# Cross-attention: the next batch's keys in steps over four head groups, loaded into their row slots by DMA

## The chip, the cores and the metric

The kernel runs on one core of a Trainium2 chip. TensorE (PE) does matrix products and transposes into PSUM banks, with a queue of its own for loading weights (PEld); VectorE (DVE), ScalarE (ACT) and GpSimd (POOL) work on elements; SyncE (SP) issues DMA transfers. Each engine works through its own list of instructions in order, and engines wait for each other at semaphores. The metric is the time of one execution in microseconds (us).

## The reference

One decoder layer on x of 4 batches x 256 tokens x 256: self-attention, cross-attention to a context of 1601 tokens per batch, and a mixture of experts, each followed by a residual and a layer norm. The change lies in the cross-attention, which is (cut):

```python
b = x.shape[0]                        # 4 batches, 256 queries each
ctx_img, ctx_txt = context[:, :257], context[:, 257:]    # 257 + 1344 keys
q = rms_norm(x @ w_q.T + b_q, g_q)    # 16 heads of 16
k = rms_norm(ctx_txt @ w_k.T + b_k, g_k)
v = ctx_txt @ w_v.T + b_v
k_img = rms_norm(ctx_img @ w_k_img.T + b_k_img, g_k_img)
v_img = ctx_img @ w_v_img.T + b_v_img
img_x = attention(q, k_img, v_img)    # a softmax of its own
txt_x = attention(q, k, v, kv_mask)   # masked to the context's length
out = (txt_x + img_x) @ w_o.T + b_o
```

## The kernel before

Batches are worked through in turn. A batch's 16 heads form four groups of four (GH), its 1601 keys 13 tiles of at most 128 (K_TILES); tile 2 holds the last image key and the first text keys, so its values are weighted in two sets. To keep fp32 precision with bf16 products, a query and a key are each split into three bf16 parts, and six products of parts stand below each other: a key head fills six slots of 16 rows, then come rows for the query's maxima and the mask (kT, 128 rows x 16 heads x 1601).

For a group, `max_chunk` (L1535) first makes scores of queries by keys in 32 pieces (8 of 257 columns, 24 of 448) and VectorE takes each piece's maximum (`maximum`, L1863). The maxima go into rows of the query stack, are turned (L1552) and copied with the queries (`copy_queries`, L1888). Then, tile by tile, `scores` (L1568, four matmuls), ScalarE's exponentials (two of 512 columns), and `weigh_values` (L1588) run; at the end the outputs are turned (L1603) and normalized.

While a plain group (g = 0 to 2) runs through its 13 tiles, the maxima of the next group are woven between. The fourth group runs in a joint stage (`batch`, L1648) together with `key_step` for the next batch: each step projects one key tile (L1435), VectorE adds the bias (L1768), ScalarE squares (L2098), POOL takes the root (L2026 to L2032), VectorE scales (L1774), ScalarE writes the high part (L2106), VectorE the rest (L1787, L1790), POOL the low part (L2047), TensorE turns the stack of six slots, head by head (sixteen bf16 transposes, L1466), and ScalarE or VectorE copies it into kT (L2116, L1798). The queries of the next batch are projected, split and turned there too (L1496). Behind the steps come the last maxima, the values and the output projection (`project_out`, L1619; `turn_x2`, L1627). SP loads the next batch's context ctxT (L1406) and its length (L1403, L1410). The order on every engine is written out by hand in these loops.

Of the kernel before, what the change touches and what calls it, by code (L numbers as in the profile page):

```python
# [10 lines left out]
BF16 = mybir.dt.bfloat16  # L11
I32 = mybir.dt.int32
# [628 lines left out]
class Room:  # L641
# [3 lines left out]
    def __init__(self, nc, lo, hi):  # L645
        self.nc, self.at, self.hi = nc, lo, hi
# [558 lines left out]
def cross_attention_and_experts(nc, dram, keep, scratch, out):  # L1205
# [10 lines left out]
    LEAD = 4  # L1216
    NORM_CHUNK = 14
# [4 lines left out]
    N_EXTRA = 7  # L1222
    V_COLS = 32

    LAG_RSTD, LAG_KN, LAG_PARTS, LAG_TURN, LAG_COPY = 2, 3, 4, 5, 6
    KEY_STEPS = K_TILES + LAG_COPY
    DVE_TILES = (5, 8)
    TURN_Q = 6

    DELAY = 1  # L1230
    JOINT_STEPS = DELAY + KEY_STEPS
    S_OUT, S_ATTN = K_TILES + 2, K_TILES + 4
    S_LOGITS, S_COMB = 1, 9


    EARLY, EARLY_STEP, PER_STEP = 2 * UNITS, K_TILES - 2, 2
    I_PROJ, I_STATS, I_NORM, I_TURN = EARLY + 1, EARLY + 2, EARLY + 9, EARLY + 13
# [3 lines left out]
    with ExitStack() as ctx:  # L1241
# [9 lines left out]
        k_stack = sb("k_stack", [P, 3, XH, P], BF16)  # L1251
# [3 lines left out]
        kn = sb("kn", [P, 2, D])  # L1255
        k_rest = sb("k_rest", [P, 2, D])
# [13 lines left out]
        weighed = Room(nc, probs_base, nc.sbuf_base)  # L1270

# [10 lines left out]
        len_i = sb("len_i", [P, 1], I32)  # L1282
        len_f = sb("len_f", [P, 1])
        valid = sb("valid", [P, K_TILES])
        extra = sb("extra", [P, K_TILES, N_EXTRA], BF16)
# [5 lines left out]
        x1c = keep.view(12 * D, [QT, D])  # L1291
# [6 lines left out]
        q_rest = yq  # L1298
        qT = sb("qTx", [P, 2, GH, T], BF16)
        mx = sb("mx2", [P, QT, GH, 2])  # L1300
# [15 lines left out]

        score = [psum(f"xscore{i}", [P, 512]) for i in range(2)]
# [4 lines left out]
        gu_banks = ((wide[:, 0, :], wide[:, 1, :]), (outs[:, :, :].rearrange("p s t -> p (s t)"), turn))  # L1322
# [3 lines left out]
        wide_bf = [wide[:, i, :].bitcast(BF16) for i in range(4)]  # L1326

        consts_in, w_o_in = keep.consts_in, keep.w_o_in
        consts_set = sem("consts_set2")
        pool_set = sem("pool_set2")  # L1330
        stack_set = sem("stack_set2")
        ctx_in, w_in = keep.ctx_in, keep.w_in
        len_in = sem("len_in")
        mix_ready, len_ready, valid_ready, mask_ready = [sem(n) for n in ("mix_ready", "len_ready", "valid_ready", "mask_ready")]
        k_done, v_done, kb_ready, v_copied, ssq_done = [sem(n) for n in ("k_done", "v_done", "kb_ready", "v_copied", "ssq_done")]
        ms_ready, rstd_ready, rv_ready, kn_ready = [sem(n) for n in ("ms_ready", "rstd_ready", "rv_ready", "kn_ready")]
        hi_done, rest_ready, mid_ready, lo_ready = [sem(n) for n in ("hi_done", "rest_ready", "mid_ready", "lo_ready")]
        extra_done, kturn_done, kcopy_act, kcopy_dve = [sem(n) for n in ("extra_done", "kturn_done", "kcopy_act", "kcopy_dve")]
        vmix_ready = sem("vmix_ready")
        x1c_ready, xb_ready, x1T_done, x1T_copied = [sem(n) for n in ("x1c_ready", "xb_ready2", "x1T_done", "x1T_copied")]  # L1340
        qp_done, yq_ready, ssq_q_done, ms_q_ready = [sem(n) for n in ("qp_done", "yq_ready", "ssq_q_done", "ms_q_ready")]
        rstd_q_ready, qn_ready, q_hi, q_rest_ready = [sem(n) for n in ("rstd_q_ready", "qn_ready", "q_hi", "q_rest_ready")]
        q_mid, q_lo, q_zeroed, qturn_done, qT0_copied = [sem(n) for n in ("q_mid", "q_lo", "q_zeroed", "qturn_done", "qT0_copied")]
# [11 lines left out]

        def kind(t):

            return 0 if t < MIX else 2 if t == MIX else 1

        def by_dve(t, half):  # L1360

            return t < DVE_TILES[half]

        def copies(dve, t, half=0):

            return sum(by_dve(u, h) == dve for u in range(K_TILES) for h in range(2) if (u, h) < (t, half))

        N_COPIES = [copies(dve, K_TILES) for dve in (False, True)]

        def wait_copies(engine, b, t, half=0):  # L1370

            engine.wait_ge(kcopy_act, at(b, N_COPIES[0], copies(False, t, half)))
            engine.wait_ge(kcopy_dve, at(b, N_COPIES[1], copies(True, t, half)))

        V_EARLY = KEY_STEPS - K_TILES

        def v_bank(t):

            return wide[:, t % 2] if t < V_EARLY else score[t % 2]

        def late_values(i):

            t, odd = divmod(i - EARLY, 2)
            return range(V_EARLY + t, V_EARLY + t + 1) if not odd and V_EARLY + t < K_TILES else ()

        assert V_EARLY % 2 == 0 and K_TILES - V_EARLY <= (N_CH - EARLY) // 2

        def max_bank(g, i):

            return score[i % 2] if g == 0 and i < EARLY else wide[:, i % 4]  # L1390

        def early_chunks(step):

            first = (step - EARLY_STEP) * PER_STEP
            return range(max(first, 0), min(max(first + PER_STEP, 0), EARLY))

        N_C = 8
# [3 lines left out]
        @block.sync  # L1401
        def _(sp):
            sp.dma_start(len_i[:, :], dram["lens"][:, 0:1].partition_broadcast(P)).then_inc(len_in, 16)  # L1403
            for b in range(1, B):
                sp.wait_ge(v_done, at(b, K_TILES, 0))
                sp.dma_start(ctxT[:, :, :], dram["ctxT"][bass.ds(b, 1)].rearrange("a (k p) t -> p (a k) t", p=P))\  # L1406
                  .then_inc(ctx_in, 16)
                sp.wait_ge(len_ready, at(b, 1, 0))
                sp.sem_inc(keep.passed, 1)
                sp.dma_start(len_i[:, :], dram["lens"][:, bass.ds(b, 1)].partition_broadcast(P)).then_inc(len_in, 16)  # L1410
            b = B - 1
            sp.wait_ge(m_written, at(b, N_GROUPS, 1))
            sp.wait_ge(s_done, at(b, N_S, 1))
            sp.wait_ge(exp_done, at(b, N_S, 1))
            sp.wait_ge(vmix_ready, at(b, 1, 1))
            experts.sp_begin(sp)
            experts.sp_rest(sp)

        @block.tensor
        def _(pe):  # L1420
# [17 lines left out]
            def project_keys(b, t):  # L1438
                if t >= 2:
                    pe.wait_ge(kb_ready, at(b, K_TILES, t - 1))  # L1440
                else:
                    pe.wait_ge(mx_ready, at(b, N_GROUPS * N_CH, 0))
                project(b, t, 0, wide[:, t % 2])

            def project_values(b, t):
                if t == 0:
                    pe.wait_ge(kb_ready, at(b, K_TILES, K_TILES))
                elif t == V_EARLY:
                    pe.wait_ge(mx_ready, at(b, N_GROUPS * N_CH, EARLY))
                elif t >= 2:  # L1450
                    pe.wait_ge(v_copied, at(b, K_TILES, t - 1))
                project(b, t, 1, v_bank(t))

            def turn_keys(b, t):
                n = SIZE[t]
                pe.wait_ge(lo_ready, at(b, K_TILES, t + 1))
                pe.wait_ge(extra_done, at(b, K_TILES, t + 1))
                for half in range(2):
                    if t and by_dve(t - 1, half):
                        pe.wait_ge(kcopy_dve, at(b, N_COPIES[1], copies(True, t - 1, half) + 1))  # L1460
                    elif t:
# [904 lines left out]
```

## Time and profile before

| what | value |
|---|---|
| median of three runs | 1280.14 us (1279.7 to 1282.0) |
| time of the profiled execution | 1279.76 us |
| its span in the trace | 1277.7 us |
| busy over the span: TensorE, VectorE, ScalarE, POOL | 1171.1, 919.9, 645.2, 446.2 us |
| self-attention; cross-attention; experts | to 381, to about 990, to the end |

The busy times say which engine is fullest over the whole; a stage can have another limit, so the stage table and the chain of waits (the work that ended last, followed back) are read for the cross-attention alone.

### The profile page before, as it was taken

What the parts mean: (1) busy time and instruction counts of PE and PEld (TensorE: products, weight loads), DVE (VectorE), ACT (ScalarE), POOL (GpSimd) and SP (SyncE); (2) the same over time, 40 slices, a digit from 0 to 9 for tenths busy, and PEclk for the clock granted to TensorE, in tenths of its full rate; (3) what the DMA queues carried; (4) which work ended last, traced back from release to release, by engine and by line L of the source; (5) the groups of instructions that cost most, each with busy time, mean ns of one, the idle gap of its engine ahead of it and who ended that gap; (6) DMA issues with size and microseconds to landing.
All of it is one profiled execution on the core that took longest, in us unless ns stands there. A gap on an engine that the chain in (4) does not pass through costs nothing.

```text
span 1277.7 us, 22105 instructions
## 1 busy us (share of the span) xinstructions
PE 1171.1 (92%) x7948; PEld 747.2 (58%) x7948; DVE 919.9 (72%) x1820; ACT 645.2 (50%) x1541; POOL 446.2 (35%) x586
## 2 busy tenths in 40 slices
PE   5999999989877899898998989988999999999997
PEld 2555555555556644574446644566444788888885
DVE  4866867767728878586876777687785767777676
ACT  1641723724705566683666746675676333333331
POOL 4754655655615500260004400053000344334333
PEclk9999999999998999998999989999999999999999
DMA  8000000000100100001000010000102333333311
GB/s 339 10 9 1 9 9 1 17 1 9 39 1 2 52 2 1 1 2 53 1 1 2 2 52 1 2 1 1 41 1 67 121 112 115 105 104 115 115 58 45
DMA packets 24367, 51.79 MB, mean 41 GB/s; under 512 B 4168, under 2 KB 8202, under 8 KB 24140
## 3 DMA queue, kind: packets, MB, share of 16 engines
q1 hardware_dynamic: 21788, 40.72, 10.1%
q10 hardware_dynamic: 2480, 9.77, 1.9%
q8 instruction: 60, 0.98, 0.3%
q14 instruction: 39, 0.32, 0.1%
HBM read 49.16 MB, written 1.32 MB: 40 GB/s over the span
## 4 chain that ended last, share of the span: by engine, by line
PE 50%; DVE 8%; issue 6%; ACT 4%; POOL 2%; POOLq 0%; DVEq 0%; ACTq 0%
PE outs L1588 8%; PE xscore L1568 8%; PE wide L846 7%; PE wide L1535 5%; PE wide L872 4%; PE outs L846 3%; PE xturn L846 3%; PE xscore L872 3%; PE wide L1435 2%; ACT probs L2167 2%; PE wide L1466 2%; DVE mx_part L1863 2%; DVE mx L1863 1%; ACT kTx L2116 1%; DVE qTx L1888 1%
## 5 line engine op out<-in xcount | busy, mean ns | idle before, releaser
L2167 ACT ACTIVATE probs<-xscore 128x512 f32<-128x512 f32 (+1 forms) x416 | 225.2, 593 | 111.2 <-PE xscore L1568 110.6
L1863 DVE TENSOR_REDUCE mx_part<-wide 128x1 f32<-128x448 f32 x352 | 197.9, 616 | 23.1 <-PE wide L1535 22.2
L1113 POOL TENSOR_TENSOR act_w<-prod,mix_w 128x512 f32<-128x512 f32 x66 | 107.2, 1624 | 183.5 <-DVE prod L1017 183.5
L1568 PE MATMUL xscore<-qTx,kTx 128*128 128x256 bf16 (+1 forms) x832 | 138.4, 285 | 14.4 <-ACT probs L2167 6.7
L1588 PE MATMUL outs<-probs,v 128*32 128x256 f32 (+2 forms) x1792 | 145.8, 400 | 0.1
L598 ACT ACTIVATE probs<-score,negm 128x128 f32<-128x128 f32 (+1 forms) x256 | 104.3, 419 | 60.6 <-DVE negm L391 52.4
L1568 PEld LDWEIGHTS xscore<-qTx,kTx 128*128 128x128 bf16 (+1 forms) x832 | 64.7, 100 | 111.8 <-ACT probs L2167 77.5
L542 POOL TENSOR_TENSOR probs<-probs,rden 128x256 f32<-128x256 f32 (+1 forms) x128 | 103.8, 842 | 59.3 <-DVE rden L407 59.3
L513 POOL TENSOR_TENSOR y_sin<-hT,sin 128x256 f32<-128x256 f32 x80 | 93.1, 1185 | 75.8 <-DVE hT L434 75.0
L1535 PE MATMUL wide<-kTx,qT 128*128 128x448 bf16 (+1 forms) x448 | 108.1, 342 | 2.2 <-ACT v L2157 1.9
L846 PE MATMUL wide<-h_parts,w_parts 128*128 128x512 f32 x420 | 103.6, 394 | 0.5 <-DVE gated L1009 0.5
L414 DVE COPY probsT<-turn 128x768 f32<-128x768 f32 x64 | 60.2, 941 | 48.4 <-PE turn L276 48.4
L846 PEld LDWEIGHTS wide<-h_parts,w_parts 128*128 128x128 f32 x420 | 78.4, 188 | 19.2 <-issue 1.3
L1435 PE MATMUL wide<-w_kv,ctxT 128*128 128x256 f32 (+1 forms) x272 | 73.6, 396 | 5.8 <-DVEq L1741 5.8
L1588 PEld LDWEIGHTS outs<-probs,v 128*32 128x32 f32 (+2 forms) x1792 | 35.6, 109 | 67.7 <-issue 35.3
L1466 PE MATMUL wide<-ident_bf,k_stack 128*128 128x128 bf16 (+1 forms) x832 | 57.9, 225 | 18.8 <-POOL k_stack L2047 12.6
L1170 ACT ACTIVATE th<-wide 128x512 f32<-128x512 f32 x35 | 21.0, 599 | 100.7 <-PE wide L846 100.7
L2013 POOL MEMSET q_stack<- 128x192 bf16 x4 | 1.0, 258 | 202.2 <-PE xturn L1552 202.2
L391 DVE TENSOR_REDUCE negm<-score 128x2 f32<-128x256 f32 (+1 forms) x128 | 64.9, 547 | 7.7 <-PE score L264 7.6
L1009 DVE SCALAR_TENSOR_TENSOR gated<-th,wide 128x512 f32<-128x512 f32 x35 | 24.1, 688 | 61.3 <-ACT th L1170 61.3
L1466 PEld LDWEIGHTS wide<-ident_bf,k_stack 128*128 128x128 bf16 (+1 forms) x832 | 50.6, 102 | 28.4 <-POOL k_stack L2047 17.6
L1863 DVE TENSOR_REDUCE mx<-wide 128x1 f32<-128x257 f32 x96 | 36.2, 419 | 38.9 <-PE wide L1535 38.9
(199 smaller groups left out, 2325.7 us busy)
## 6 DMA issues: line engine op xcount, KB each, us to landing
mix_w<-mix_rows SPq DMA_DIRECT2D x66, 256.0 KB, 3.4
weights<-in_pairs SPq DMA_DIRECT2D x33, 384.0 KB, 3.1
ctxT<-in_ctxT SPq DMA_DIRECT2D x3, 1601.0 KB, 6.8
shared<-in_qkv_wT ACTq DMA_DIRECT2D x3, 1024.0 KB, 9.8
w_out<-in_out_wT ACTq DMA_DIRECT2D x1, 2048.0 KB, 19.1
ctxT<-in_ctxT ACTq DMA_DIRECT2D x1, 1601.0 KB, 20.7
b_qkv<-in_qkv_b ACTq DMA_DIRECT2D x3, 512.0 KB, 10.8
xT<-in_xT SPq DMA_DIRECT2D x4, 256.0 KB, 2.7
```

Source lines behind the costliest of these rows:

```text
L513: op = nc.gpsimd.tensor_tensor(y_sin[:, i % 3, :].rearrange("p (h d) -> p h d", d=DH)[:, :, lo:lo + DH // 2], y[:, i % 3, :].rearrange("p ...
L542: op = nc.gpsimd.tensor_tensor(p, p, rden[:, g % 3, q, two].unsqueeze(2).broadcast_to([P, HEADS_H, hi - lo]), ALU.mult)
L598: op = nc.scalar.activation(probs[:, h % PROB_SLOTS, side, lo:hi], score[:, h % 2, side, lo:hi], ACT.Exp, bias=negm[:, g % 3, q, m:m + 1], ...
L846: mm = nc.tensor.matmul(bank[:, :], self.w_parts[slot][:, w, lo:lo + P], self.h_parts[c][:, h, k, :], start=(k == 0 and i == 0), stop=(k = ...
L1113: self.nc.gpsimd.tensor_tensor(self.act_w[:, par, :], self.prod[:, par, :], self.mix[c][:, slot, :], ALU.mult)\
L1435: mm = nc.tensor.matmul(out[0:n, 0:D], keys, w, start=(i == 0), stop=(i == len(parts) - 1))
L1466: mm = nc.tensor.transpose(wide_bf[2 + half][:, e * P:e * P + n], k_stack[0:n, t % 3, 8 * half + e, :], ident_bf[0:n, 0:n])
L1535: nc.tensor.matmul(max_bank(g, i)[:, 0:cols], qT0[:, h, q * P:(q + 1) * P], kT[:, h, lo:lo + cols], start=True, stop=True).then_inc(wide_d ...
L1568: mm = nc.tensor.matmul(score[pair][0:n, e * T:(e + 1) * T], kT[:, g * GH + j, t * P:t * P + n], qT[:, g % 2, j, :], start=True, stop=True)
L1588: mm = nc.tensor.matmul(outs[32 * j:32 * j + V_COLS, side_, :], v1[0:rows, v_tile, g * GH + j, :], probs[0:rows, (slot + j // 2) % 6, j % ...
L1863: nc.vector.tensor_reduce(mx_part[:, q, e, c - 1:c] if c else mx[:, q, e, 0:1], max_bank(g, i)[:, 0:cols], AX_X, ALU.max).then_inc(mx_read ...
L2167: nc.scalar.activation(probs[0:n, m % 6, :, :].rearrange("p e t -> p (e t)"), score[pair][0:n, :], ACT.Exp).then_inc(exp_done, 1)
```

## The change

Only `cross_attention_and_experts` changes, with a few rows of constants from the host. The joint stage goes: all four groups run as quarters (`quarter`) of 13 tiles, 52 steps a batch, with the next group's maxima in each, and the next batch's keys are made in numbered steps (`prepare`): projections of a key tile at the steps of KEY_STEP, transposes at FILL_STEP, queries at X_STEP to TURN_Q_STEP, values in the last quarter.

POOL now scales the keys (in two operations). Two tiles at a time are turned as fp32, unsplit, by two transposes a tile into one PSUM bank (a fill; seven a batch). The split follows on the turned keys: high part on ScalarE, rest on VectorE, the two lower parts on POOL. Parts are stored to DRAM (`store_keys`, three transfers a fill), and six transfers a group (`load_keys`) bring them into the row slots of kT, 16 partitions each; group 0 is loaded in two pieces. The constant rows are loaded once, the mask row per group. The maxima use a ring of three banks instead of four, and one bank (`work`) serves the projections, fills and turns of a later batch. The first batch's keys are made ahead in a loop of their own.

```diff
-    LEAD = 4
...
+    LEAD = 3
+    RING = 3
...
+    KEY_STEP = (4, 5, 6, 8, 10, 11, 14, 16, 19, 21, 23, 25, 28)
+    FILL_STEP = (9, 13, 17, 22, 26, 30, 32)
+    X_STEP, Q_STEP = 15, 18
+    SPLIT_STEP = (22, 23, 40, 41)
+    TURN_Q_STEP = (31, 33, 44, 46)
+    WO_STEP, LN_STEP, X2_STEP = 7, 11, 14
+    T_OUT, T_ATTN, T_WRITE, T_TURN = 3, 5, 10, 11
...
+    FILLS = [range(t, min(t + 2, K_TILES)) for t in range(0, K_TILES, 2)]
+    N_F = len(FILLS)
+    FIRST_COLS = 2 * 3 * P
...
-            for b in range(1, B):
-                sp.wait_ge(v_done, at(b, K_TILES, 0))
-                sp.dma_start(ctxT[:, :, :], dram["ctxT"][bass.ds(b, 1)].rearrange("a (k p) t -> p (a k) t", p=P))\
-                  .then_inc(ctx_in, 16)
...
+            def store_keys(b, u):
+
+                n, lo = fill_cols(u), FILLS[u][0] * P
+                sp.wait_ge(part_step, at(b, 2 * N_F, 2 * u + 2))
+                for part in range(3):
+                    sp.dma_start(k_rows[b, part, :, lo:lo + n].rearrange("(d p) n -> p d n", p=P),
+                                 k_parts[:, (b * N_F + u) % 2, part, :, 0:n]).then_inc(k_stored[(b * N_F + u) % 2], 16)
...
+            def load_keys(b, g, lo, hi, done):
+
+                for slot, part in enumerate(PART_OF_SLOT):
+                    sp.dma_start(kT[slot * XD:(slot + 1) * XD, g * GH:(g + 1) * GH, lo:hi],
+                                 k_rows[b, part, g * GH * XD:(g + 1) * GH * XD, lo:hi].rearrange("(h d) n -> d h n", d=XD))\
+                      .then_inc(done, 16)
...
+            for b in range(B):
+                for u in range(3):
+                    store_keys(b, u)
+                if b == 0:
+                    sp.wait_ge(rows_in, 16)
+                else:
+                    sp.wait_ge(s_done, at(b - 1, N_S, 2 * K_TILES))
+                wait_stored(b * N_F + 3)
+                load_mask(b, 0, k_first_in)
+                load_keys(b, 0, 0, FIRST_COLS, k_first_in)
+                for u in range(3, N_F):
+                    store_keys(b, u)
+                wait_stored((b + 1) * N_F)
+                load_keys(b, 0, FIRST_COLS, L_ALL, k_in[0])
+                for g in range(1, N_GROUPS):
+                    if b:
+                        sp.wait_ge(s_done, at(b - 1, N_S, 2 * K_TILES * (g + 1)))
+                    load_mask(b, g, k_in[g])
+                    load_keys(b, g, 0, L_ALL, k_in[g])
+                if b + 1 < B:
+                    sp.wait_ge(v_done, at(b, K_TILES, K_TILES))
+                    sp.dma_start(ctxT[:, :, :], dram["ctxT"][b + 1:b + 2].rearrange("a (k p) t -> p (a k) t", p=P))\
+                      .then_inc(ctx_in, 16)
...
-            def turn_keys(b, t):
-                n = SIZE[t]
-                pe.wait_ge(lo_ready, at(b, K_TILES, t + 1))
-                pe.wait_ge(extra_done, at(b, K_TILES, t + 1))
...
-                    for e in range(8):
-                        mm = nc.tensor.transpose(wide_bf[2 + half][:, e * P:e * P + n],
-                                                 k_stack[0:n, t % 3, 8 * half + e, :], ident_bf[0:n, 0:n])
...
+            def turn_keys(b, u):
+
+                if b:
+                    work_read(pe, b, FILL_STEP[u])
+                elif u >= 2:
+                    pe.wait_ge(rest_ready, at(b, N_F, u - 1))
+                for t in FILLS[u]:
+                    n = SIZE[t]
+                    pe.wait_ge(kn_ready, at(b, K_TILES, t + 1))
+                    for k in range(KT):
+                        lo = k * 2 * P + (t % 2) * P
+                        mm = nc.tensor.transpose(fill_bank(b, u)[:, lo:lo + n], kn[0:n, t % 4, k * P:(k + 1) * P], keep.ident[0:n, 0:n])
+                mm.then_inc(kturn_done, 1)
...
+            def prepare(b, step):
+
+                if step in KEY_STEP:
+                    project_keys(b, KEY_STEP.index(step))
+                if step in FILL_STEP:
+                    turn_keys(b, FILL_STEP.index(step))
+                if step == X_STEP:
+                    turn_x1(b)
+                if step == Q_STEP:
+                    project_q(b)
+                if step in TURN_Q_STEP:
+                    turn_q(b, TURN_Q_STEP.index(step))
+                if step >= (N_GROUPS - 1) * K_TILES:
+                    project_values(b, step - (N_GROUPS - 1) * K_TILES)
...
+            def quarter(b, g):
+
+                following = after(b, g)
                 scores(b, g, 0)
...
+                for t in range(K_TILES):
+                    if t + 1 < K_TILES:
+                        scores(b, g, t + 1)
+                    for i in chunks_at(t):
+                        max_chunk(*following, i)
+                    weigh_values(b, g, t)
+                    if t == T_OUT and (b or g):
+                        turn_outputs(*before(b, g))
+                    if t == T_TURN:
+                        turn_maxima(*following)
+                        if after(*following)[0] < B:
+                            for i in range(LEAD):
+                                max_chunk(*after(*following), i)
+                    if b and g == 0 and t == T_ATTN:
+                        turn_attn(b - 1)
+                    if b and g * K_TILES + t == WO_STEP:
+                        project_out(b - 1)
+                    if b and g * K_TILES + t == X2_STEP:
+                        turn_x2(b - 1)
+                    if b + 1 < B:
+                        prepare(b + 1, g * K_TILES + t)
...
+            def split_rest(b, u):
+
+                n, ring = fill_cols(u), (b * N_F + u) % 2
+                dve.wait_ge(hi_done, at(b, N_F, u + 1))
+                if b or u >= 2:
+                    dve.wait_ge(part_step, at(b, 2 * N_F, 2 * u - 2))
+                nc.vector.tensor_tensor(k_rest[:, ring, :, 0:n], fill_view(b, u)[:, :, 0:n], k_parts[:, ring, 0, :, 0:n], ALU.subtract)\
                   .then_inc(rest_ready, 1)
...
-                dve.wait_ge(rest_ready, at(b, K_TILES, t + 1))
-                nc.vector.tensor_copy(stack[:, :, 3 * XD:5 * XD].rearrange("p h (s d) -> p h s d", s=2),
-                                      rest.unsqueeze(2).broadcast_to([n, XH, 2, XD])).then_inc(mid_ready, 1)
...
+            def quarter(b, g):
+
+                following = after(b, g)
+                for t in range(K_TILES):
+                    step = g * K_TILES + t
+                    if b + 1 < B and step - 1 in FILL_STEP:
+                        split_rest(b + 1, FILL_STEP.index(step - 1))
+                    for i in chunks_at(t):
+                        maximum(*following, i)
+                    if t == T_OUT + 1 and (b or g):
+                        normalize_outputs(*before(b, g))
+                    if t == T_WRITE:
+                        write_maxima(*following)
...
+            def normalize(b, t):
+
+                n = SIZE[t]
+                pool.wait_ge(root_step, root_at(b, t, 3))
+                if t >= 4:
+                    pool.wait_ge(kturn_done, at(b, N_F, (t - 4) // 2 + 1))
+                else:
+                    pool.wait_ge(kturn_done, at(b, N_F, 0))
+                nc.gpsimd.tensor_scalar(kn[0:n, t % 4, :], yk[0:n, t % 4, :], rstd_v[0:n, t:t + 1], None, ALU.mult).then_inc(root_step, 1)
+                pool.wait_ge(root_step, root_at(b, t, 4))
+                nc.gpsimd.tensor_tensor(kn[0:n, t % 4, :], kn[0:n, t % 4, :], g_k[kind(t)][0:n, :], ALU.mult).then_inc(kn_ready, 1)
...
+            def lower_parts(b, u):
+
+                n, ring = fill_cols(u), (b * N_F + u) % 2
+                pool.wait_ge(rest_ready, at(b, N_F, u + 1))
+                nc.gpsimd.tensor_copy(k_parts[:, ring, 1, :, 0:n], k_rest[:, ring, :, 0:n]).then_inc(part_step, 1)
+                pool.wait_ge(part_step, at(b, 2 * N_F, 2 * u + 1))
+                nc.gpsimd.tensor_tensor(k_parts[:, ring, 2, :, 0:n], k_rest[:, ring, :, 0:n], k_parts[:, ring, 1, :, 0:n], ALU.subtract)\
+                  .then_inc(part_step, 1)
...
+            def high_part(b, u):
+
+                n, use = fill_cols(u), b * N_F + u
+                act.wait_ge(kturn_done, at(b, N_F, u + 1))
+                if use >= 2:
+                    act.wait_ge(k_stored[use % 2], 48 * (use // 2))
+                nc.scalar.activation(k_parts[:, use % 2, 0, :, 0:n], fill_view(b, u)[:, :, 0:n], ACT.Copy).then_inc(hi_done, 1)
```

TensorE, before: one steady step of the joint stage, with the query turn (xturn) and the sixteen turns of the stack ahead of the values.

```order
L1496 MATMUL xturn<-ident_bf,q_stack 128x128 x8
L1466 MATMUL wide<-ident_bf,k_stack 128x128 x16
L1588 MATMUL outs<-probs,v 32x256 x4
L1568 MATMUL xscore<-qTx,kTx 128x256 x4
L1435 MATMUL wide<-w_kv,ctxT 128x256 x2
```

TensorE, after: tiles 9 and 10 of a first quarter, a fill (L1561) at step 9 and a projection (L1529) at step 10; kn are the scaled keys.

```order
L1647 MATMUL xscore<-qTx,kTx 128x256 x4
L1613 MATMUL wide<-kTx,qT 128x448 x3
L1667 MATMUL outs<-probs,v 32x256 x4
L1561 MATMUL wide<-ident,kn 128x128 x4
L1647 MATMUL xscore<-qTx,kTx 128x256 x4
L1667 MATMUL outs<-probs,v 32x256 x4
L1529 MATMUL wide<-w_kv,ctxT 128x256 x2
```

The sixteen turns per tile are gone; four turns per two tiles, with fp32 operands, stand behind the values of a tile. The first projection of a batch (step 4) stands there with its waits:

```order
L1613 MATMUL wide<-kTx,qT 128x448 [waits mx_ready2] x3
L1667 MATMUL outs<-probs,v 32x256 [waits exp_done2,v_copied]
L1667 MATMUL outs<-probs,v 32x256 x3
L1529 MATMUL wide<-w_kv,ctxT 128x256 [waits v_copied,kb_ready,ctx_in]
L1529 MATMUL wide<-w_kv,ctxT 128x256
```

It waits for the next batch's context (ctx_in) in the middle of a quarter, where it stood at the head of the joint stage. SP's list before held one context and one length a batch:

```order
L1403 DMA len_i<-in_lens 128x1
L1406 DMA ctxT<-in_ctxT 128x2x1601 [waits v_done]
L1410 DMA len_i<-in_lens 128x1 [waits len_ready]
L1406 DMA ctxT<-in_ctxT 128x2x1601 [waits v_done]
L1410 DMA len_i<-in_lens 128x1 [waits len_ready]
```

SP, after: the second batch's loads into kT, from the second piece of group 0 on.

```order
L1475 DMA kTx<-key_parts 16x4x833 [waits k_stored1,k_stored0]
L1475 DMA kTx<-key_parts 16x4x833 x5
L1480 DMA kTx<-key_masks 1x4x1601 [waits s_done]
L1475 DMA kTx<-key_parts 16x4x1601 x6
L1480 DMA kTx<-key_masks 1x4x1601 [waits s_done]
L1475 DMA kTx<-key_parts 16x4x1601 x6
L1480 DMA kTx<-key_masks 1x4x1601 [waits s_done]
L1475 DMA kTx<-key_parts 16x4x1601 x6
L1504 DMA ctxT<-in_ctxT 128x2x1601 [waits v_done]
```

The context (ctxT) now stands behind all loads of the batch, each group of which waits until the scores of the same group of the batch before are done (s_done).

## Rows read from the trace of the kernel before

**Rows 1.** Busy time by stage: one row each, columns named in the first line.
```profile
core 0: us, PE busy (x) PEld busy (x) DVE busy (x) ACT busy (x) POOL busy (x), PEclk, DMA share, GB/s
381.00:445.60 64.60, 53.61 (x408) 41.88 (x407) 55.15 (x132) 36.70 (x74) 35.91 (x73) 0.92 0.06 18
...
470.00:492.80 22.80, 21.97 (x212) 10.05 (x212) 18.75 (x43) 14.67 (x27) 0.00 (x0) 1.00 0.01 2
492.80:515.20 22.40, 21.57 (x208) 9.78 (x212) 18.47 (x42) 14.68 (x27) 0.00 (x0) 1.00 0.00 1
515.20:595.30 80.10, 69.61 (x604) 48.96 (x604) 57.06 (x142) 52.70 (x105) 30.95 (x71) 0.98 0.06 20
595.30:620.00 24.70, 23.75 (x201) 10.25 (x204) 18.11 (x40) 14.11 (x26) 0.52 (x2) 0.86 0.03 9
895.20:963.70 68.50, 65.75 (x612) 29.71 (x616) 55.34 (x123) 46.67 (x85) 0.00 (x0) 0.98 0.06 20
```

**Rows 2.** Chain of waits, TensorE's pieces: start us, us, what.
```profile
548.07 0.87 PE wide L1435 x4
548.93 0.45 PE xturn L1496 x8
549.38 0.89 PE wide L1466 x16
550.27 0.57 PE outs L1588 x8
550.84 0.54 PE xscore L1568 x4
...
568.06 0.46 PE xturn L1603 x4
...
580.77 1.73 PE outs L1619 x8
...
594.71 0.12 PE wide L1535
...
607.00 0.57 PE wide L1535 x3
```

**Rows 3.** Chain of waits, a root, the wait behind it, the tail's maxima.
```profile
523.51 0.20 POOL ms L2026
...
524.41 0.19 POOL rstd_v L2032
524.60 5.88 issue
...
585.20 3.71 DVE mx_part L1863 x7
```

**Rows 4.** Groups by line, 381 to 990: engine, operation, count | busy us, mean ns | idle before.
```profile
L1823 DVE CAST q_stack<-shared 128x256 bf16<-128x256 f32 x24 | 7.0, 345 | 0.0
...
L2059 POOL TENSOR_TENSOR x_bias<-shared 128x512 f32<-128x512 f32 x4 | 5.1, 1283 | 0.0
...
L2075 POOL MEMSET v<- 128x3360 f32 x1 | 2.9, 2949 | 0.0
...
L2004 POOL COPY shared<-x_keep 128x512 f32<-128x512 f32 x3 | 1.8, 612 | 0.5 <-issue 0.5
```

**Rows 5.** The lengths' tile (len_i): issue durations in ns, landing times.
```profile
L1410 SPq DMA_DIRECT2D len_i<-in_lens x3: 402/403/403, 441.8 to 740.5; - x3
...
DMA to landing us min/median/max: 2.5/6.3/6.5
```

**Rows 6.** Windows, columns of rows 1: clock behind the tail, load of L2328, ctxT.
```profile
595.30:603.30 8.00, 7.10 (x40) 2.89 (x40) 3.63 (x10) 3.67 (x7) 0.52 (x2) 0.57 0.07 24
331.00:333.00 2.00, 2.00 (x19) 1.34 (x18) 1.47 (x3) 0.59 (x2) 1.10 (x2) 1.00 0.07 23
593.00:595.00 2.00, 0.91 (x12) 0.76 (x12) 1.04 (x6) 0.00 (x0) 0.00 (x0) 1.00 0.99 413
```

More of the change, by code:

```diff
@@ L1321, in cross_attention_and_experts @@
         turn = psum("xturn", [P, 512])
-        gu_banks = ((wide[:, 0, :], wide[:, 1, :]), (outs[:, :, :].rearrange("p s t -> p (s t)"), turn))
+        outs_flat = outs[:, :, :].rearrange("p s t -> p (s t)")
+        work = wide[:, 3]
+        gu_banks = ((wide[:, 0, :], wide[:, 1, :]), (outs_flat, turn))
         y_banks = ((wide[:, 2, :], wide[:, 3, :]), score)
@@ L1354, in at, with root_at @@
             return b * per_batch + (1 + count)
+        def root_at(b, t, count):
+            return 1 + (3 * t if b == 0 else 3 * K_TILES + 4 * ((b - 1) * K_TILES + t)) + count
         def kind(t):
             return 0 if t < MIX else 2 if t == MIX else 1
[L1360 to L1397, printed above, removed]
+        def after(b, g):
+            return (b, g + 1) if g + 1 < N_GROUPS else (b + 1, 0)
+        def before(b, g):
+            return (b, g - 1) if g else (b - 1, N_GROUPS - 1)
@@ L2076, in _ @@
                     pool.wait_ge(pool_set, 4)
-                key_step(0, step)
-            for b in range(0, B - 1):
-                batch(b)
-            add_out_bias(B - 1)
+                    mix_values(0)
+            add_out_bias(0)
+            for b in range(B):
+                for step in range(N_GROUPS * K_TILES):
+                    if b and step == WO_STEP + 2:
+                        root(b - 1)
+                        add_out_bias(b)
+                    if b + 1 < B:
+                        prepare(b + 1, step)
             experts.pool_pad(pool)
@@ new lines, in quarter @@
+            def quarter(b, g):
+                for t in range(K_TILES):
+                    step = g * K_TILES + t
+                    exponentials(b, g, t)
+                    if b and g == 0 and t == T_ATTN + 1:
+                        copy_attn(b - 1)
+                    if b and step == X2_STEP + 1:
+                        copy_hT(b - 1)
+                    if b + 1 < B and step:
+                        prepare(b + 1, step - 1)
+                    if b + 1 == B:
+                        place_early(g, t)
+                copy_outputs(b, g)
+                if b + 1 < B and g + 1 == N_GROUPS:
+                    copy_values(b + 1, K_TILES - 1)
```

825 lines of the change are left out of this document (404 added, 421 removed).

## Prediction

> **What bounds the kernel now.** I read the stage table first [rows 1]. Cross-attention makes the first batch's keys in 64.6 us; then each of four batches runs three plain groups (24.7, 22.8 and 22.4 us), and three batches end in a joint stage of 80.1 us, in which the fourth group, the next batch's keys and the first maxima share the engines. From one first copy of queries to the next it is 22.8 + 22.4 + 80.1 + 24.7 = 150.0 us. TensorE is busy 21.6 of the 22.4 us of a plain group and 69.6 of the 80.1 of a joint stage, so TensorE's work is the first term and the holes of the joint stage the second.
>
> The chain of waits gives the pitch of each piece at full clock, shorter than the mean durations of the groups [rows 2]. A steady joint step is 0.87 (one projection, four passes) + 0.45 (query turn) + 0.89 (sixteen stacked key turns) + 0.57 (values) + 0.54 (scores) = 3.32 us, all TensorE. A plain group needs 13 x 0.54 for scores, 14 x 0.57 for values (the mixed tile has two sets), 24 x 0.19 + 8 x 0.12 for maxima, and for two turns 0.45 (eight of bf16, as for the queries) + 0.46 (four of fp32): 21.4 us, against 22.4 measured in the best. A batch of before needs 4 x 21.4 + 24.4 (28 projections at 0.87) + 6.6 (x1 turn 0.45, q 1.7, four query turns 1.8, attention turn, output projection and x2 turn 2.65) + 13 x 0.89 = 128.2 us of its 150.0. The other 21.8 are waits: 5.88 us on the chain in which the keys' first root is done and its key waits for VectorE, which works in order; a tail in which VectorE's maxima alone run, seven in 3.71, 0.53 each [rows 3]; and the clock, granted at 0.57 (near the lower of its levels, 1.2 of 2.4 GHz) in the eight microseconds behind that tail [rows 6], which makes the group there 24.7 us instead of 22.8.
>
> **The change, part by part.**
>
> TensorE: the 13 x 0.89 = 11.6 us of stacked turns go; 26 fp32 turns of 128 columns come, priced by the four fp32 turns of 0.46 us [rows 2], 0.115 each, 3.0 us. A batch needs 128.2 - 11.6 + 3.0 = 119.6 us.
>
> Waits that stay or come, each with the engine in front. (a) At each group's end the next scores wait for ScalarE's two exponentials; the best group of before loses 22.4 - 21.4 = 1.0 [rows 1, 2]; four of them, 4.0. (b) A fill ends in ScalarE's copy (about 0.6) and VectorE's subtraction (as much again) ahead of its maxima; with a ring of three PSUM banks and 3 x 0.53 us of maxima in a plain tile of 1.68 us there is about 0.1 us of slack, so the fills followed by maxima (five of seven) cost some 0.5 each: 2.5. (c) At step 22 the fill meets the first query split (seven small VectorE operations, the longest 0.35 us [rows 4], about 1.8) and step 23's projection waits for the one work bank: 1.7. (d) The two splits of the last quarter and the projection behind the first fill: 1.3. Sum 9.5, so a batch takes 129 us; nothing (120) and double (139) are the bounds. Batch 0 has no predecessor's epilogue (3.1 us of TensorE): 126. The last batch's three groups get that epilogue and lose the clock dip (24.7 - 22.8 = 1.9): 68.5 + 3.1 - 1.9 = 70 [rows 1]. Other work rides in cover: VectorE is busy 18.1, 18.8, 18.5 and 57.1 us of the 150, 112 in all [rows 1], and the change only takes work off it (the keys' scaling and the copies into slots go); ScalarE is busy 52.7 of the 80.1 and loses copies; POOL gets 13 x (1.1 for the root [rows 3], two scalings of together about 1.6) + 7 x 2.0 for the lower parts [rows 4], about 50. If VectorE's cover goes, TensorE waits through the ring.
>
> The opening: POOL is the fullest engine. 13 roots at 1.1 [rows 3], seven lower parts at 2.0 (0.61 by the 512-wide copy, 1.28 by the 512-wide addition, a gap), the memset of 2.9 [rows 4] and some 7 of constant rows, mixed values and small ones: 38 us from 380. VectorE's mask row, with nothing like it in the trace, may hold the start from 0 to 6; I take 3 and some 3 of waits. The last lower part ends near 424 and its store lands near 427 (0.4 an issue, 2.5 to land, by the lengths [rows 5]). Then the second load of group 0, 16 maxima (8.5) and 2.0 of turning them and copying queries follow.
>
> DMA: new, and on the path. Each group needs six loads into 16 partitions, four heads, 3202 B each, 1.23 MB; four groups a batch. All stand in SP's one queue, and the next batch's ctxT stands behind them; TensorE waits for ctxT in order at step 4, with scores, values and maxima queued behind. The queue is first in, first out as far as rows show: the 0.5 KB of lengths land 2.5 us after issue alone and 6.5 behind ctxT [rows 5]. The trace has no load into 16 partitions. The nearest rows are ctxT into 128 partitions, 413 GB/s at a DMA share of 0.99, and the 254 KB of gain rows (L2328) into 127, 23 GB/s at a share of 0.07, one engine's worth [rows 6]: one partition changes the rate eighteenfold. Ends for a group: 3.0 us and 53 us. By these two, a count that sixteen divides may use all engines; 16 is one, but it reaches an eighth of the partitions. Neither row is nearer in kind, so I take about their geometric mean, 100 GB/s, 12.1 us a group, keeping both ends.
>
> The Trainium skill, page "SBUF — State Buffer", section "Door 1: The DMA port swizzle", says the rate follows the ports that the partitions reach and lists 104 GB/s for partitions 0 to 15. No run here shows it; by it a group takes 11.8 us and the sum below falls by about 2.
>
> At 12.1 us: the rest of group 0 (0.64 MB) takes 6.3 and is in at about 436; first queries copied at 446.5 (before 445.7). Step 4 ends 10.2 us later (five tiles of 1.68, the mixed tile's 0.57, 1.2 for the first exponentials) plus 1.9 for the clock, at 459; ctxT lands behind three groups and its own 4 us, at about 476 (1.6 MB at 413 GB/s): **a stall of 17 us**, and 1.9 for the clock after it. In the next two batches group 3 is released when its last scores are issued, 3.5 us ahead of the last values; its load ends 12.1 + 1.1 (issues, landing) - 3.5 = 9.7 and ctxT 14.7 us after these, while step 4 ends at 10.2: 4.5 + 1.9 each, 135.4 a batch. Loads of the other groups have three steps or more (7 us) of slack.
>
> **Sum.** 446.5 + (126 + 17 + 1.9) + 2 x 135.4 + 70 = 932.2, where before has 963.7 [rows 1]; the last group and the experts stay. -31.5 us on 1279.76 us (span 1277.7 and 2.1 around it, 0.4 under the median of 1280.14): **1248 us**.
>
> **Rivals.**
>
> Fast loads: if 16 partitions run near the 128-partition rate, the rest of group 0 is in at 430.6, queries are copied at 441.3, ctxT comes in time, and 441.3 + 126 + 258 + 70 = 895.3: -68 us, **1211**. For it: the sixteen-way split, and DMA idle through the batches (shares of 0.00 to 0.06 in the stages [rows 1]). Against: the 23 GB/s row [rows 6]. The Trainium skill, page "DMA: Bandwidth & Descriptors", section "Why a DMA increments its semaphore by 16 and not by 1", lets 127 partitions use one engine and a multiple of 16 all sixteen. The 23 GB/s row agrees for 127; by that rule alone this rival holds.
>
> Slow loads, the other side: the same queue, with each group's load L above 17.9 us (under 69 GB/s). The opening moves by 0.52 L, the first stall by 3 L, the next two by L each: 5.5 L in all, so the forecast's 31.5 are gone 5.8 us above 12.1. At half the rate taken, L = 24, the kernel takes 1248 + 5.5 x 11.9 = **1313**. For it: rows of 3202 B, and a wait in TensorE's own order that nothing can fill. Against: with all engines at work the rate must fall to a sixth of 413.
>
> VectorE takes over: in the ten tiles with maxima a quarter holds 18 to 20.5 us for VectorE and 20 to 26 for TensorE. If its small operations and the waits for ScalarE run a fifth longer, each of twelve quarters loses about 1.5 us more: **1266** with my loads, 1229 with loads near 413 GB/s.
>
> The change not doing what it says: if keys for quarter 0 came too late every time, the joint stage's holes would come back elsewhere; the steps leave 7 us for a chain of about 4 (root, scale, turn), so I give it nothing of its own.
>
> **How the numbers follow.** Forecast (loads at 80 to 150 GB/s, waits as summed) 0.50; fast loads 0.25; VectorE behind, with slow or middling loads 0.13; slow loads past the turning point 0.12. The forecast is the likeliest case's. Range: 1211 less a little for fewer waits, 1209; upward past VectorE's 1266 to 1274, leaving out most of the slow loads and a corner of the fast loads. A measurement of this kernel tells 0.2%, about 2.6 us, from no change. Faster 0.85 (forecast, fast, most of VectorE's), same 0.03, slower 0.12.
>
> **What would show it.** A load of a group takes 12 us from issue to landing (3: fast; 18: slow). TensorE shows one wait of about 17 us for ctxT near 459 and two of 4 to 5 us; scores and values keep their pitch; the turns of keys total 3 us a batch; first queries near 446; batches apart by 145, 135, 135. Granted clock 1.00 but behind the stalls. I am wrong if TensorE waits for the maxima or for kn in most steps, or if the opening is long past 446.

## The result, and the profile after

The changed kernel takes 1274.74 us (median of 20 runs, 1271.51 to 1279.4), the one before 1280.28 us (20 runs): ratio 0.9959, 95% interval 0.9950 to 0.9969. It is faster, but by 5.5 us where 31.5 were forecast. The profiled execution took 1276.2 us and spans 1274.4.

The first copies of queries divide the cross-attention into the parts of the prediction's sum. These are rows of VectorE's timeline after the change (start us, us, engine, line, operation), the first of each batch and the last of all:

```profile
456.93 0.69 DVE L1955 COPY qTx<-xturn 128x1024 bf16<-128x1024 bf16 x1 [1.13 <-PE xturn L1631]
...
600.63 0.69 DVE L1955 COPY qTx<-xturn 128x1024 bf16<-128x1024 bf16 x1 [2.66 <-PE xturn L1631]
...
741.50 0.69 DVE L1955 COPY qTx<-xturn 128x1024 bf16<-128x1024 bf16 x1 [2.66 <-PE xturn L1631]
...
883.93 0.69 DVE L1955 COPY qTx<-xturn 128x1024 bf16<-128x1024 bf16 x1 [2.65 <-PE xturn L1631]
...
960.39 0.69 DVE L1955 COPY qTx<-xturn 128x1024 bf16<-128x1024 bf16 x1 [1.00 <-PE xturn L1631]
```

| part | forecast | measured | missed by |
|---|---|---|---|
| first queries copied at | 446.5 | 456.9 | 10.4 |
| batch 0 | 144.9 | 143.7 | -1.2 |
| batch 1 | 135.4 | 140.9 | 5.5 |
| batch 2 | 135.4 | 142.4 | 7.0 |
| last three groups | 70 | 76.5 | 6.5 |
| end | 932.2 | 960.4 | 28.2 |

Behind 960.4 nothing changed: 314.0 us to the end of the span, as before (1277.7 - 963.7). Between the two profiled executions 3.3 us are gained, all of it ahead of this point.

The stage table of the changed kernel (columns of [rows 1]): the end of the opening, batch 0's first quarter, batch 1's four quarters, and the last plain quarter. Counted from copy to copy, a quarter begins at tile 11 (of 0 to 12), where the maxima are turned; so steps 11 and 12 lie at the head of the second quarter here, step 23 at its end:

```profile
430.00:456.90 26.90, 15.64 (x41) 4.25 (x42) 17.27 (x40) 0.28 (x1) 3.66 (x5) 0.50 0.76 106
456.90:499.70 42.80, 30.31 (x226) 15.76 (x225) 21.03 (x46) 16.06 (x37) 11.27 (x24) 0.81 0.53 86
...
600.60:639.00 38.40, 33.99 (x258) 19.04 (x257) 23.54 (x55) 17.87 (x41) 13.15 (x25) 0.96 0.37 76
639.00:679.20 40.20, 34.90 (x263) 19.70 (x261) 28.96 (x72) 21.09 (x50) 22.50 (x40) 0.92 0.20 46
679.20:706.90 27.70, 26.68 (x244) 13.19 (x242) 21.04 (x47) 18.40 (x36) 12.81 (x20) 1.00 0.22 56
706.90:741.50 34.60, 33.84 (x274) 20.03 (x273) 21.62 (x56) 19.53 (x40) 1.75 (x2) 1.00 0.67 84
...
936.60:960.40 23.80, 22.64 (x212) 9.99 (x214) 18.82 (x43) 15.94 (x29) 0.00 (x0) 1.00 0.01 2
```

The third and fourth quarter are what the change promised: TensorE is busy 26.7 of 27.7 and 33.8 of 34.6 us. The first two are not: they hold holes, stretches in which TensorE idles. What TensorE waited for between 440 and 960 us (engine, line, releaser: us in total, times, longest):

```profile
PE wide L1529 <- DMA ctxT<-in_ctxT: 18.5, 3, 11.6
PE xscore L1647 <- ACT probs L2277: 12.9, 15, 2.5
PE wide L1529 <- DVE k_rest L1883: 8.1, 6, 2.4
PE wide L1613 <- DMA kTx<-key_parts: 7.4, 1, 7.4
```

The context (11.6, 3.3 and 3.6 us), and in batches 1 and 2 a wait of 2.5 us for exponentials and in every batch one of 2.4 for a subtraction. The chain of waits shows what stands behind the last two, in batch 1 (start us, us, what):

```profile
639.64 1.08 DVE mx L1926 x3
640.72 1.18 DVE z L1990 x2
641.90 0.34 DVE yk L1863
...
642.59 0.19 ACT junk L2232
...
643.26 0.98 ACT probs L2277 x2
...
672.12 0.54 DVE q_stack L1913 x3
...
672.68 0.79 DVE shared L1915
...
674.10 0.69 DVE k_rest L1883
...
674.83 2.08 PE wide L1529 x4
```

The rows on shared and q_stack are the query split. At 640.72 VectorE runs the layer norm's scalings of step 11 ahead of a key tile's bias (yk); ScalarE's square (junk) waits for that bias with the exponentials queued behind it, and TensorE for these. At 672 the query split stands ahead of the fill's subtraction (k_rest), and the projection waits for that. Windows of 2 us around the second hole (columns of [rows 1]) show what a hole costs besides its length:

```profile
672.00:674.00 2.00, 0.44 (x8) 0.00 (x0) 1.90 (x8) 1.05 (x3) 1.34 (x3) 1.00 0.16 18
674.00:676.00 2.00, 1.17 (x3) 0.99 (x4) 1.76 (x8) 0.00 (x0) 0.00 (x0) 0.71 0.00 0
676.00:678.00 2.00, 2.00 (x11) 1.11 (x13) 1.02 (x5) 0.59 (x3) 0.00 (x0) 0.50 0.00 0
```

TensorE idles 2.4 us at full clock, then works at a granted 0.71 and 0.50 (the lower level, 1.2 of 2.4 GHz): 2 x (0.29 + 0.50) = 1.6 us more are lost.

The opening ends late by its stores (chain of waits; the last row is the context, issued at 452.4 and landed at 479.5):

```profile
423.77 5.15 DMA key_parts<-k_parts
...
429.00 0.61 ACT k_parts L2241
...
434.78 3.77 DMA key_parts<-k_parts
...
452.39 27.09 DMA ctxT<-in_ctxT
```

The sixth fill's high part (429.00) waits for the store of the fourth, since the stored parts have two buffers, and that store stands behind the first loads of group 0 in SP's list. POOL, next in line, idles 7.9 us meanwhile.

### The profile page after: what moved, and what is told of

It is laid out like the page before. It is cut to its first block, busy times and chain, and to the rows that moved or that the text cites. A ratio compares the mean times of both kernels' runs of the same rounds, so it can differ in the third digit from the quotient of the medians.

```text
span 1274.4 us, 20658 instructions
## 1 busy us (share of the span) xinstructions
PE 1150.3 (90%) x7220; PEld 718.9 (56%) x7220; DVE 861.4 (68%) x1703; ACT 569.1 (45%) x1465; POOL 502.1 (39%) x618
## 4 chain that ended last, share of the span: by engine, by line
PE 49%; DVE 8%; DMA 5%; ACT 3%; issue 3%; SPq 2%; POOL 1%; POOLq 0%; DVEq 0%; ACTq 0%
PE wide L846 7%; PE outs L1667 7%; PE wide L1529 7%; PE xscore L1647 5%; PE wide L1613 5%; DMA ctxT<-in_ctxT 4%; PE wide L872 4%; PE outs L846 3%; PE xturn L846 3%; PE xscore L872 3%; DVE mx_part L1926 3%; ACT probs L2277 2%; SPq L1475 1%; DMA key_parts<-k_parts 1%; DVE k_rest L1883 1%
## 5 line engine op out<-in xcount | busy, mean ns | idle before, releaser
L1926 DVE TENSOR_REDUCE mx_part<-wide 128x1 f32<-128x448 f32 x384 | 214.5, 616 | 51.4 <-PE wide L1613 51.2
L1613 PE MATMUL wide<-kTx,qT 128*128 128x448 bf16 (+1 forms) x512 | 129.9, 352 | 20.2 <-issue 8.6
L1529 PE MATMUL wide<-w_kv,ctxT 128*128 128x256 f32 (+1 forms) x360 | 103.2, 413 | 32.4 <-DMA ctxT<-in_ctxT 18.5
L1647 PEld LDWEIGHTS xscore<-qTx,kTx 128*128 128x128 bf16 (+1 forms) x832 | 73.3, 101 | 79.7 <-ACT probs L2277 54.1
L1529 PEld LDWEIGHTS wide<-w_kv,ctxT 128*128 128x128 f32 (+1 forms) x360 | 63.1, 194 | 60.7 <-issue 21.8
L1613 PEld LDWEIGHTS wide<-kTx,qT 128*128 128x128 bf16 x512 | 50.9, 101 | 55.2 <-DVE mx_part L1926 19.4
L2232 ACT ACTIVATE junk<-yk 128x256 bf16<-128x256 f32 (+1 forms) x52 | 21.6, 416 | 120.7 <-DVE yk L1863 120.7
L1926 DVE TENSOR_REDUCE mx<-wide 128x1 f32<-128x257 f32 x128 | 46.6, 417 | 37.6 <-PE wide L1613 37.6
```

Of the source, the lines that this page charges most:

```text
L1529: mm = nc.tensor.matmul(out[0:n, 0:D], keys, w, start=(i == 0), stop=(i == len(parts) - 1))
L1613: nc.tensor.matmul(max_bank(b, g, i)[:, 0:cols], qT0[:, h, q * P:(q + 1) * P], kT[:, h, lo:lo + cols], start=True, stop=True).then_inc(wid ...
L1647: mm = nc.tensor.matmul(score[pair][0:n, e * T:(e + 1) * T], kT[:, g * GH + j, t * P:t * P + n], qT[:, g % 2, j, :], start=True, stop=True)
L1926: nc.vector.tensor_reduce(mx_part[:, q, e, c - 1:c] if c else mx[:, q, e, 0:1], max_bank(b, g, i)[:, 0:cols], AX_X, ALU.max).then_inc(mx_r ...
```

## The experiments

The first theory after the result: the context queues behind the loads, the opening's stores behind the first load, and two short VectorE blocks tear holes that half clock behind them lengthens. The rivals: DMA engines that are full anyway, and a VectorE whose list is the limit wherever the holes show.

**The context's load earlier.** The four lines below go from behind the loop over groups into it, behind group 1:

```diff
                     load_keys(b, g, 0, L_ALL, k_in[g])
-                if b + 1 < B:
-                    sp.wait_ge(v_done, at(b, K_TILES, K_TILES))
-                    sp.dma_start(ctxT[:, :, :], dram["ctxT"][b + 1:b + 2].rearrange("a (k p) t -> p (a k) t", p=P))\
-                      .then_inc(ctx_in, 16)
+                    if g == 1 and b + 1 < B:
+                        sp.wait_ge(v_done, at(b, K_TILES, K_TILES))
+                        sp.dma_start(ctxT[:, :, :], dram["ctxT"][b + 1:b + 2].rearrange("a (k p) t -> p (a k) t", p=P))\
+                          .then_inc(ctx_in, 16)
```

> The context's load is moved in SP's list from behind group 3's loads to behind group 1's; nothing else changes. Queue theory: TensorE's three waits for ctxT (11.6, 3.3 and 3.6 us) go and with them the half clock behind each (about 2 us), so batch 0 falls from 143.7 to about 130, batches 1 and 2 by about 5 each: near 1252 us. Rival, the DMA engines are simply full (share above 1.0 while groups load): ctxT, then shared with the loads, lands nearly as late, or group 2's load now comes late for its maxima; under 6 us are gained: above 1269 us.

Measured: 1250.94 us, ratio to before 0.9775 (0.9757 to 0.9793). No wait for ctxT is left; among the longest of TensorE's waits (same view) stand

```profile
PE xscore L1647 <- ACT probs L2277: 13.5, 16, 2.7
...
PE wide L1529 <- DVE k_rest L1883: 8.1, 6, 2.4
```

about as before. It is 23.8 us under the changed kernel: 18.5 were the waits, and the rest, about 5, goes with the half clock behind them (batch 0's first quarter has a granted 0.95 here instead of 0.81). The queue theory holds; the rival falls, though the DMA engines show a share above 1.0 while groups load.

**All stores first, in the opening.**

```diff
-                for u in range(3):
+                ahead = 3 if b else N_F
+                for u in range(ahead):
                     store_keys(b, u)
...
-                for u in range(3, N_F):
+                for u in range(ahead, N_F):
```

> In the first batch alone the stores of all seven fills stand ahead of group 0's loads in SP's list (three before). Ring theory: the sixth fill's high part no longer waits 8.6 us for the store of the fourth, POOL's last lower part ends near 425 instead of 433, the queries are first copied near 449 instead of 456.9: about 8 us less, 1267 us; but the first piece of group 0, issued at 420 now, comes later, so that the first sixteen maxima no longer hide and eat up to 4 of the 8. Rival, the opening is held by POOL or by the rate of the loads: under 2 us, above 1272.

Measured: 1271.58 us, 0.9939 (0.9916 to 0.9961). POOL's last lower part ends at 427.1 instead of 433, so the buffers did hold it (its first projection starts 2.0 us earlier, so some 4 us are the order's); but the first maxima start at 437.6 instead of 431.8, and the queries are copied 76.2 us behind the first projection, where kernels with the old order take 74.5 to 77.2. Nothing is gained in the opening. The 3 us come from ctxT, which lands relatively earlier (longest wait 8.2 instead of 11.6).

**One load of 96 partitions a group.**

```diff
-                for slot, part in enumerate(PART_OF_SLOT):
-                    sp.dma_start(kT[slot * XD:(slot + 1) * XD, g * GH:(g + 1) * GH, lo:hi],
...
+                half = (g % 2) * 24 * XD
+                sp.dma_start(kT[0:6 * XD, g * GH:(g + 1) * GH, lo:hi],
+                             k_rows[b].rearrange("s r n -> (s r) n")[half:half + 24 * XD, lo:hi].rearrange("(h p) n -> p h n", p=6 * XD))\
+                  .then_inc(done, 16)
```

The waits for the loads count fewer transfers accordingly. This kernel reads other rows of the stored parts, so its scores are not the reference's; its time alone is of use.

> Each group is loaded by one transfer into 96 partitions (four heads, rows of 3202 B, the same bytes) instead of six into 16; it reads other rows of the stored parts, so the scores are not the reference's. Partition theory: the rate of 125 GB/s comes from reaching 16 partitions at a time; with 96 a group takes 3 to 4 us instead of 10, ctxT lands in time in every batch, the waits of 11.6, 3.3 and 3.6 go, and the opening gains about 3: near 1248. Row theory: rows of 3202 B limit each of the sixteen engines; a group still takes about 10 us; only 2.5 us of issue a group are saved: above 1265.

Measured: 1247.01 us, 0.9742 (0.9724 to 0.9760), and no wait for ctxT. Windows while groups load, in this kernel and then in that with the earlier context:

```profile
446.00:448.00 2.00, 1.77 (x5) 0.40 (x4) 2.00 (x5) 0.00 (x0) 0.00 (x0) 0.79 1.03 242
```

```profile
464.00:470.00 6.00, 6.00 (x53) 3.04 (x49) 4.83 (x10) 3.08 (x8) 0.23 (x2) 1.00 1.04 124
```

The same bytes in rows of the same length move at 242 GB/s instead of 124 (224 to 242 in this kernel's windows of 2 us from 444 to 452; 120 to 131 in the changed kernel's from 445 to 469), at the same DMA share. So one transfer into 96 partitions is nearly twice as fast as six into 16 each; issuing the six takes 2.8 of some 10 us and isn't the limit. That the partitions reached at a time set the rate, and not the number of transfers, is the likelier reading; the two changed together. It isn't the 413 of ctxT [rows 6], whose rows are longer: that length takes part too is only argued.

**A projection one step later.**

```diff
-    KEY_STEP = (4, 5, 6, 8, 10, 11, 14, 16, 19, 21, 23, 25, 28)
+    KEY_STEP = (4, 5, 6, 8, 10, 11, 14, 16, 19, 21, 24, 25, 28)
```

> One projection of a key tile moves from step 23, right behind the fill of step 22, to step 24. One-bank theory: the 2.4 us in which TensorE waits for the subtraction behind the query split go in each of three batches, and the half clock behind them (about 2 us): 9 to 13 us less, near 1264. Rival, VectorE's own work sets this stretch: the hole moves to the next wait and under 3 us are gained: above 1271.

Measured: 1281.86 us, 1.0022 (1.0010 to 1.0033): 7 us slower than the changed kernel. TensorE's waits:

```profile
PE xturn L1631 <- DVE q_stack L1946: 11.9, 4, 3.2
...
PE wide L1529 <- DVE k_rest L1883: 0.9, 3, 0.4
```

The wait for the subtraction went from 8.1 us to 0.9, and the turn of the maxima, which waited 2.3 in all, now waits 11.9: VectorE reaches the end of the quarter no sooner, and the projection comes on top. The third quarters grow from 27.9, 27.7 and 27.9 us to 30.4, 31.6 and 29.6, while the second shrink by 1.4 in all. The one-bank theory falls; VectorE's list holds this stretch.

**Query splits later, on top of the earlier context.**

```diff
-    SPLIT_STEP = (22, 23, 40, 41)
+    SPLIT_STEP = (25, 29, 40, 41)
```

> On top of the earlier context load (1250.9 us): the first two query splits of VectorE move from steps 22 and 23 to steps 25 (a tile without maxima) and 29. The run with the projection at step 24 took away the wait at step 23 and gained nothing, so VectorE's list is what holds steps 22 to 24. VectorE theory: with 2 x 2 us of splits out of it, the wait of 2.4 us at the projection goes without another coming, and the half clock behind it: 3 to 4.5 us in each of three batches, near 1239. Rival, the third quarter is now held by VectorE instead: it grows from 27.8 by what the second gives up, and the whole stays within 3 us of 1250.9.

Measured: 1245.54 us, 0.9737 (0.9702 to 0.9772); 5.4 under the earlier context alone, but two of the four runs took 1241.4 and 1241.9 and two 1249.2 and 1249.8, so by the whole times the gain isn't clear of the noise. In the trace, which is of the fastest run, the second quarter falls from 38.6, 39.9 and 38.8 us to 33.7, 35.1 and 35.3, the third grows from 27.8, 28.1 and 27.7 to 29.8 each. Both theories have a part: the hole goes (the longest wait for a subtraction is 0.4 us), and VectorE takes back 2 of some 4.5 us a quarter later.

**Layer norm one step later, on top of the earlier context.**

```diff
-    WO_STEP, LN_STEP, X2_STEP = 7, 11, 14
+    WO_STEP, LN_STEP, X2_STEP = 7, 12, 14
```

> On top of the earlier context load (1250.9 us): the layer norm's two scalings on VectorE move from step 11, where they stand ahead of a key tile's bias, to step 12, a tile without maxima. Theory: at step 11 to 12 TensorE's scores wait 2.5 us for exponentials that stand in ScalarE's list behind the square of a key tile, which waits for its bias behind the scalings; with these gone the wait falls under 1 us and the half clock behind it goes: 3 to 4.5 us in batches 1 and 2, near 1243. Rival, the wait is ScalarE's or VectorE's whole load and shows up a tile later: within 3 us of 1250.9.

Measured: 1243.49 us, 0.9716 (0.9692 to 0.9740), 7.5 under the earlier context alone. The longest wait for exponentials falls from 2.7 to 1.3 us; the second quarters of batches 1 and 2 from 39.9 and 38.8 to 37.0 and 37.4. These are 4.3 of the 7.5 us; the rest lies in stretches that the edit doesn't touch, and the opening alone ends between 454.4 and 458.5 us in kernels that share it.

**Five stores first, on top of the earlier context** (the edit of all stores first, with 5 for N_F).

> On top of the earlier context load (1250.9 us): in the first batch the stores of five fills (before: three, and in an earlier run all seven) stand ahead of the first piece of group 0's loads. Theory: POOL's last part ends near 427 instead of 433 and the first sixteen maxima still run under the second piece's load: first queries near 450 instead of 456.7, 1245 us. Rival, the first piece's load and the last two stores share the DMA engines, so that one of them comes late: above 1249.

Measured: 1247.1 us, 0.9735 (0.9715 to 0.9756). From the first projection to the copy of queries 72.6 us, where kernels with the old order take 74.5 to 77.2: some 3 us, half of what was expected; in the two kernels below with the same order it takes 74.2 and 73.9, so 2 us is nearer. The chain shows where the rest went:

```profile
429.58 5.12 DMA key_parts<-k_parts
...
436.96 4.41 DMA kTx<-key_parts
```

The last store takes 5.1 us to land behind the first load, and the second piece can only then be issued.

**A ring of four for the last maxima**, on top of the earlier context: `max_bank` and its wait use four banks for the last group alone.

> On top of the earlier context load (1250.9 us): the maxima of the last group of the last batch alone use four banks in turn instead of three. Ring theory: the last plain quarter, 23.8 us from one copy of queries to the next where the kernel before takes 22.8 for a like group, falls to 22.8, since the 0.9 us of VectorE's normalization at tile 4 no longer stops TensorE; the whole falls by 1 us. Rival, the order of the pieces or three leading pieces instead of four cost it: 23.8 stays.

Measured: 1250.63 us, 0.9766 (0.9743 to 0.9788), from two runs; the last plain quarter 23.2 instead of 23.8 us. The third bank accounts for 0.6 of the 1.0 us by which a plain quarter exceeds its like of before (22.8 us, with all 32 pieces of maxima inside it too); the rest is open.

**All together, and without the splits.** The four moves in one kernel, and the same with the splits left at 22 and 23.

> All four moves together: the context's load behind group 1's, query splits at steps 25 and 29, layer norm at step 12, five stores ahead of the first load. If the holes are separate places, their gains add: 1250.9 - 5 (split) - 7 (layer norm) - 4 (stores) = 1235 us. If VectorE's list as a whole sets the second and third quarter, split and layer norm overlap there: 1240 or more.

> The same without the move of the query splits. Separate holes: 1250.9 - 7 - 4 = 1240 us, some 5 over the run with all four, and again a wait of about 2.4 us at step 23 in each of three batches, with half clock behind it. If VectorE's whole list is the limit, both runs agree within 2 us.

Measured: 1241.0 us, 0.9686 (0.9667 to 0.9705), with the splits moved, 1242.78, 0.9707 (0.9692 to 0.9722), without: the gains don't add, and the two intervals overlap. The hole is gone in the first and back in the second (TensorE's waits between 452 and 965 us, two rows of the first kernel, then of the second):

```profile
PE wide L1614 <- DVE mx_part L1927: 5.4, 27, 0.4
...
PE wide L1530 <- DVE k_rest L1884: 2.1, 6, 0.4
```

```profile
PE wide L1530 <- DVE k_rest L1884: 8.1, 6, 2.4
...
PE wide L1614 <- DVE mx_part L1927: 2.3, 12, 0.4
```

Stage rows of batch 1's second and third quarter with all moves:

```profile
617.70:653.10 35.40, 33.27 (x262) 18.83 (x260) 26.14 (x57) 20.39 (x50) 21.64 (x38) 0.95 0.22 52
653.10:683.00 29.90, 27.58 (x245) 13.31 (x243) 25.85 (x62) 18.91 (x38) 13.72 (x24) 1.00 0.23 57
```

Together 65.3 us, as without the splits (37.3 + 27.9 = 65.2); in batches 0 and 2 the sum falls by 1.5 each. So most of what the hole gave up is paid back a quarter later, in waits for VectorE's maxima (5.4 us in all instead of 2.3) among others. That fits a list of VectorE that holds both quarters together; what TensorE's pace would be without it, no run shows. Either kernel beats the changed one by about 2.5% and the one before by 3%.

## Why the prediction missed

**The cost removed was about right.** The stacked turns went; four fp32 turns take 0.59 us on the chain instead of the 0.46 assumed (0.9 us a batch), and the quarters without holes run at TensorE's pace.

**The load's rate was about right.** 12.1 us a group was a mean of two ends, so that it came near is luck; at 124 GB/s it is 9.9. The Trainium skill, page "SBUF — State Buffer", section "Door 1: The DMA port swizzle", lists 104 GB/s for partitions 0 to 15; the windows of the changed kernel show 120 to 131, with six ranges of 16 queued behind each other, so the measured number stands. ctxT landed at 479.5 (forecast 476), the stall was 11.6 us instead of 17, since step 4 came later (467.9 instead of 459), and 3.3 and 3.6 instead of 4.5. By the row on ctxT alone, as in the rival with loads near 413 GB/s, nothing would have stalled. A DMA share above 1.0 shows all engines at work on 16 partitions, as that rival supposed, yet at 124 GB/s; and the kernel with wide loads took 1247, not 1211, so that rival's sum lacked the same terms as mine.

**The opening's step failed** (10.4 us). The last lower part was put near 424 and ended at 433: the wait of ScalarE for a store two fills back was not in the sum, nor that this store queues behind the first load. POOL idled 7.9 of these 9 us, and with all stores first some 4 of them come back. Behind the last part the chain took 23.9 us where 22.5 were forecast: the store 5.5 instead of 3, priced from lengths alone, the load less and the maxima as forecast. The order alone isn't worth 10 us: in the kernels with other orders POOL ends earlier, but the first load or the last store then comes later, and 0 to 3 us are left. How fast the opening can be stays open.

**"Waits that stay or come" was mis-sized** (5.5 and 7.0 us in batches 1 and 2). Term (c), 1.7 us, measured 2.4 and 1.6 of half clock behind it; the layer norm's place at step 11, counted as covered, opened 2.5 us and half clock. The clock was charged only behind ctxT's stalls. That VectorE has room, 112 of 150 us, was an average: in the second quarter its list, in order, ends last. My rival on VectorE, put at 0.13, comes nearest, with a top of 1274, but not as priced: it spread 1.5 us over each of twelve quarters, and the loss sits at two places of the second quarters, while the third and fourth keep TensorE's pace. Batch 0 came within 1.2 us by luck: its stall was 5.4 us shorter than forecast, and the hole at step 23 with its half clock took some 2.3 of that back and a wait for exponentials another 1.3.

**The last three groups** (6.5 us): 1.9 was taken off for a clock dip, of which the 68.5 us of before, at a clock of 0.98 [rows 1], held about 1.4; the values of the last two key tiles, two projections of 0.87 that fall behind the copy of queries, were left out; plain quarters are 1.0 us longer, 0.6 of it by the ring of three, which the forecast charged to fills alone. These come to some 5 us; the rest is open.

## What to carry to other kernels

A load that a program waits for in order should stand in its queue ahead of loads that have a whole quarter to land; here a move of four lines brought the rewritten kernel four times what the rewrite itself had brought. Where an engine works in order, its share over a batch doesn't tell whether it covers a stretch: sum its list between two waits. The holes of 2.4 and 2.5 us on TensorE had half clock behind them: such a hole costs more than its length.

## What the runs showed of the hardware

A hole of 2.4 us on TensorE cost another 1.6 us by the granted clock (0.71, then 0.50). Loads by six transfers into 16 partitions each moved 120 to 131 GB/s, and by one into 96 partitions 224 to 242, with the DMA engines' share above 1.0 in both: a full share stood beside two rates.
